# Two feed-forward stages as 64 slots, with eight quantiser chunks in the cross attention

## What was changed

Both feed-forward stages are written as one run of 64 slots (4 groups of 16 chunks) with 8 more slots at the end. Each engine has its list of slots; the loop over groups is gone. Weights come in 32 pieces of 128 x 512: six are turned ahead of the first slot, the others within slots 0 to 13, at most two a slot. The rows of the next group are turned within the slots of the group before, into a second buffer; the result of a group is turned back and normalised within the slots of the group after, one batch at a time, and stored batch by batch. y leaves PSUM on ScalarE instead of VectorE. The first weight loads of `fq_` are also started before the stage. In `fs_` the quantiser has two chunks instead of four and spreads their trials over GpSimd and VectorE; the cross attention has eight instead of six. The signals of the weight loads keep semaphores of their own, in the causal attention as well.

```diff
--- before.py
+++ after.py
+FFN_CHUNKS = 2
...
-        NC = 12 - NKV_CHUNKS
+        NC = 16 - NKV_CHUNKS - FFN_CHUNKS
...
-        w = weights(units)
...
-        g = Group(ph, ctx, G, src, src, dst, True, keys, bank[0:2])
-        b, N = g.bank, g.N
-        y = g.ybank = Bank(sem(f"{ph}_y"), sem(f"{ph}_y_free"), [("y", f) for f in range(KC)], bank[2:6])
...
-        qz = Quantiser(ph, ctx, t["L1_ffn_w_fc"], w_fc_q, 12, 4) if signed else None
...
+        N, BG = G * S, B // G
+        NS = HC * BG
+        NT = NS + 8
         parts = 1 if signed else 2
+        HR = 3
...
+        quarter = lambda n: raw[n // 4][:, n % 4 * 512:(n % 4 + 1) * 512]
+        if signed:
+            raw_piece = [quarter(n) for n in range(8)]
+            x = [sb(f"{ph}_x{n}", [S, D], F32, ctx)[:] for n in range(2)]
+            res = [sb(f"{ph}_res{n}", [S, D], F32, ctx)[:] for n in range(4)]
+            out_scale = sb(f"{ph}_out_scale", [P, KC], F32, ctx)
+        else:
+            raw_piece = [quarter(n) for n in (0, 1, 2, 3, 6, 7)]
+            x = [quarter(n)[0:S, :] for n in (4, 5)]
+            res = [quarter(n)[0:S, :] for n in range(4)]
+        PR, NC = len(raw_piece), FFN_CHUNKS if signed else 0
+        qz = Quantiser(ph, ctx, t["L1_ffn_w_fc"], w_fc_q, 16 - NC, NC, on_pool=True, depth=2, on_dve=QUANT_ON_DVE) if signed else None
+        h_bank, y_bank, tail_bank, aux_bank = bank[0:2], bank[2:6], bank[6], bank[7]
...
+        order = [("u", 0), ("u", 1)] + [("d", 0, r) for r in range(KC)]
+        pieces_in = {}
+        for m in range(HC):
+            own = ([("d", 1 + m // 4, m % 4)] if m < 12 else []) + ([("u", m + 2)] if m < 14 else [])
+            pieces_in[m] = [len(order) + k for k in range(len(own))]
+            order += own
+        NP = len(order)
+        number = {piece: k for k, piece in enumerate(order)}
+        bank_of_first = [bank[n] for n in (2, 3, 4, 5, 6, 7, 0, 1, 6, 7)]
+        cols = lambda j: slice(j * S, (j + 1) * S)
+        rows_of = lambda a, e: a.rearrange("(b t) d -> b t d", t=S)[e, :, :]
+        turns = {HC * (g - 1) + 5 + 2 * j: 4 * g + j for g in range(1, BG) for j in range(G)}
+        tails = {HC * (g + 1) + 4 + 2 * j: 4 * g + j for g in range(BG - 1) for j in range(G)}
+        tails.update({NS + 2 + j: 4 * (BG - 1) + j for j in range(G)})
+        last_tail = 4 * (BG - 1)
+        norms = {m + (2 if e < last_tail else 1): e for m, e in tails.items()}
...
+        def early():
+            for s_, n in old_raw:
+                sp.wait_ge(s_, n)
+            for m in range(PR):
+                load_piece(m)
+        def quant_at(m):
+            return 3 * m // 4 if 3 * m // 4 != 3 * (m - 1) // 4 else None
...
+                if m == HC:
+                    since(sp, w_done, NP - 1)
+                    for e in range(4):
+                        load_res(e)
+                for i in range(NC):
+                    if m == 32 * (i + 1):
+                        qz.store(i)
+                if m - 2 in norms and norms[m - 2] < last_tail:
+                    e = norms[m - 2]
+                    since(sp, out_in[e % 4], e // 4)
+                    load_res(e + 4)
+                if m - 1 in norms:
+                    e = norms[m - 1]
+                    since(sp, normed, e)
+                    sp.dma_start(rows_of(dst, e), res[e % 4]).then_inc(out_in[e % 4].sem, 16)
+                if m == NS - 8:
+                    load_next()
...
-            with pe.Fori(0, g.iters) as i:
-                g.turn_x(i)
-                g.x_ready(i)
-                for c in range(HC + 2):
-                    if c < HC:
-                        up(i, c)
-                    if c >= 2:
-                        down(i, c - 2)
-                g.tail_pe(i)
...
+            def up(m):
+                g, c = divmod(m, HC)
+                since(pe, activated, m - 2)
+                if g == 0:
+                    since(pe, w_done, number["u", c])
+                if c == 0:
+                    since(pe, x_lo, 4 * g + 3)
...
+            def down(m):
+                g, c = divmod(m, HC)
+                since(pe, h_lo, m)
+                if g == 0:
+                    since(pe, w_done, number["d", c // 4, 3])
                 for f in range(KC):
-                    key = ("y", f)
                     if c == 0:
-                        pe.wait_ge(y.free, y.at(i, key))
-                    ps, s_, n = y.of(key)[:, 0:N], slice(f * P, (f + 1) * P), c % ring
+                        since(pe, y_out, KC * (g - 1) + f)
...
+            for m in range(6):
+                turn_piece(m, bank_of_first[m])
+            for e in range(4):
+                if e >= 2:
+                    since(pe, w_done, 2 + e)
+                turn_x(e, bank_of_first[6 + e])
+            for m in range(NT):
+                if m < NS:
+                    up(m)
+                for k in pieces_in.get(m, []):
+                    if order[k][0] == "d":
+                        since(pe, w_done, max(n for n in range(k) if order[n][0] == "d"))
+                        since(pe, x_lo, 3)
+                        turn_piece(k, tail_bank)
+                    else:
+                        since(pe, w_done, max(n for n in range(k) if order[n][0] == "u"))
+                        since(pe, x_lo, max([3] + [e for n, e in turns.items() if n < m]))
+                        turn_piece(k, aux_bank)
+                if 2 <= m < NS + 2:
+                    down(m - 2)
+                if m in turns:
+                    e = turns[m]
+                    if e < 8:
+                        since(pe, w_done, max(n for k in range(m + 1) for n in pieces_in.get(k, [0])))
+                    since(pe, x_lo, e - 1)
+                    turn_x(e)
+                if m in tails:
+                    turn_back(tails[m])
...
+                since(act, scale_made, 0)
+            for m in range(NT):
+                if m < NS:
+                    since(act, up_full, m)
+                    since(act, h_lo, m - 2)
+                    if signed:
+                        nc.scalar.activation(v[m % 2][:], h_bank[m % 2][:, 0:N], ACT.Relu,
+                                             scale=small["us"][:, m % HC:m % HC + 1]).then_inc(activated.sem, 1)
+                    else:
+                        nc.scalar.activation(v[m % 2][:], h_bank[m % 2][:, 0:N], ACT.Relu).then_inc(activated.sem, 1)
                 if not signed:
-                    act.wait_ge(squared.sem, squared.at(i, c))
-                act.wait_ge(used.sem, used.at(i, c))
-                copy_hi(hh[c % ring][:], v2[c % 2][:]).then_inc(hhi.sem, 1)
-            with act.Fori(0, g.iters) as i:
-                g.x_hi(i)
-                for c in range(HC + 1):
-                    if signed and c:
-                        qz.square(i, c - 1)
-                    if c < HC:
-                        act.wait_ge(b.sem, b.at(i, ("h", c)))
-                        act.wait_ge(hlo.sem, hlo.at(i, c))
+                    for k in pieces_in.get(m, []):
+                        piece_hi(k, tail_bank if order[k][0] == "d" else aux_bank)
+                if m < NS:
+                    since(act, activated if signed else squared, m)
+                    g, c = divmod(m - HR, HC)
+                    if c < HC - 1:
+                        since(act, used, (HC - 1) * g + c)
+                    else:
+                        since(act, y_full, KC * g + KC - 1)
+                    copy_hi(hh[m % HR][:], v[m % 2][:]).then_inc(h_hi.sem, 1)
+                if signed:
+                    for k in pieces_in.get(m, []):
+                        piece_hi(k, tail_bank if order[k][0] == "d" else aux_bank)
+                if quant_at(m) is not None:
+                    for i in range(NC):
+                        if 0 <= quant_at(m) - 24 * i - 3 < 16:
+                            qz.square(i, quant_at(m) - 24 * i - 3)
+                if m % HC == 1 and m > HC:
+                    g = m // HC - 1
+                    for f in range(KC):
+                        since(act, y_full, KC * g + f)
+                        since(act, tail_turned, 4 * g - 1)
                         if signed:
-                            nc.scalar.activation(v[c % 2][:], b.of(("h", c))[:, 0:N], ACT.Relu,
-                                                 scale=small["us"][:, c:c + 1]).then_inc(b.free, 1)
+                            nc.scalar.activation(yT[:, f, :], y_bank[f][:, 0:N], ACT.Copy, scale=out_scale[:, f:f + 1])\
+                                .then_inc(y_out.sem, 1)
                         else:
-                            nc.scalar.activation(v[c % 2][:], b.of(("h", c))[:, 0:N], ACT.Relu).then_inc(b.free, 1)
-                    if signed and c < HC:
-                        act.wait_ge(b.free, b.given(i, ("h", c)))
-                        split(i, c)
-                    if not signed and c:
-                        split(i, c - 1)
```

(176 more changed lines are left out.)

120 lines of the change are left out of this document (58 added, 62 removed).

## The computation

```python
# layer 0 feed-forward
up_w = sign(up_weight); down_w = sign(down_weight)        # (2048, 512), (512, 2048)
hidden = relu(einsum('bsd,hd->bsh', x, up_w) * up_scale)
out = einsum('bsh,dh->bsd', hidden, down_w) * down_scale * output_scale
# layer 1 feed-forward
h = maximum(x @ mse_quant_dequant(w_fc).T, 0.0)           # w_fc (2048, 512)
out = (h * h) @ mse_quant_dequant(w_proj).T               # w_proj (512, 2048)
# mse_quant_dequant: blocks of 64; of 16 shrunken scales the one of least error
for s in linspace(0.4, 1.0, 16):
    scale = base * s
    err = sum((clip(round(wb / scale), -15, 15) * scale - wb) ** 2)
```

## The kernel as it stood

| what | value |
|---|---|
| median of 3 runs | 3420.49 us (3419.67 to 3423.7) |
| the profiled execution, time | 3424.33 us |
| the profiled execution, span | 3422.6 us |
| TensorE matmul busy | 2870.3 us (84%) |
| VectorE busy | 2186.4 us (64%) |
| ScalarE busy | 1663.6 us (49%) |
| GpSimd busy | 1454.3 us (42%) |
| granted TensorE clock, mean | 0.913 |

### Profiler output for the unedited kernel

How to read it: one execution, slowest core, us unless ns; L and a number is a source line. 1 busy time by engine, 2 the same in 40 slices (tenths; PEclk the granted TensorE clock), 3 DMA queues, 4 the chain that set the end, 5 groups by cost and what they waited for, 6 DMA issues and landing times. The chain is left out here.

```text
span 3422.6 us, 50078 instructions
## 1 busy us (share of the span) xinstructions
PE 2870.3 (84%) x16144; PEld 2552.0 (75%) x16144; DVE 2186.4 (64%) x4362; ACT 1663.6 (49%) x4231; POOL 1454.3 (42%) x1793
## 2 busy tenths in 40 slices
PE   5699999658999999967777799999999846659998
PEld 4588888647888888856766688888888835548898
DVE  3468887546878887753677476777676857653333
ACT  1156666306888777624333455566565523332211
POOL 0067777304666673110000477888878920000000
PEclk9899999768999999988988899999999967779999
DMA  3544555244333333323111312212111133330110
GB/s 127 185 140 149 156 153 168 89 121 137 113 110 108 110 104 115 107 64 109 35 35 47 119 53 92 76 37 84 58 62 52 39 103 92 93 130 17 29 30 28
DMA packets 217239, 314.16 MB, mean 92 GB/s; under 512 B 47554, under 2 KB 113190, under 8 KB 214918
## 3 DMA queue, kind: packets, MB, share of 16 engines
q1 hardware_dynamic: 217030, 311.57, 29.4%
HBM read 215.15 MB, written 96.37 MB: 91 GB/s over the span
## 5 line engine op out<-in xcount | busy, mean ns | idle before, releaser
L923 POOL TENSOR_TENSOR mh_quant_d<-mh_quant_a,mh_quant_d 128x512 f32<-128x512 f32 x208 | 277.2, 1333 | 17.4
L998 ACT ACTIVATE mh_quant_d<-mh_quant_d 128x512 f32<-128x512 f32 x256 | 159.8, 624 | 120.6 <-POOL mh_quant_d L923 120.6
L901 DVE TENSOR_REDUCE mh_quant_err<-mh_quant_d 128x8 f32<-128x512 f32 x256 | 173.5, 678 | 37.6 <-ACT mh_quant_d L998 35.8
L1643 PE MATMUL bank<-ga_eT,ga_v 128*128 128x400 f32 (+1 forms) x384 | 169.8, 524 | 25.9 <-DVE ga_zl L1829 25.8
L917 POOL TENSOR_SCALAR mh_quant_d<-mh_quant_a 128x512 f32<-128x512 f32 x208 | 133.0, 639 | 133.7 <-DVE mh_quant_err L901 84.0
L1600 PE MATMUL bank<-ga_xt,ga_wqh 128*128 128x400 f32 x512 | 177.1, 408 | 1.6 <-DVE ga_xt L163 1.6
L1793 ACT ACTIVATE ga_e<-ga_e,ga_nm 100x361 f32<-100x361 f32 x256 | 152.9, 597 | 36.7 <-DVE ga_nm L1888 35.1
L1916 POOL TENSOR_TENSOR ga_qrs<-ga_qms,minus_half 100x4 f32<-100x4 f32 x64 | 68.1, 1063 | 228.6 <-DVE ga_qms L1823 228.6
L2098 DVE TENSOR_TENSOR fq_v<-fq_v 128x400 f32<-128x400 f32 x64 | 36.8, 576 | 198.7 <-ACT fq_v L2071 198.7
L1882 DVE SCALAR_TENSOR_TENSOR ga_e<-bank,ga_qrs,ga_mask 100x361 f32<-100x361 f32 x256 | 151.3, 591 | 18.6 <-PE bank L169 17.5
L1789 ACT ACTIVATE ga_e<-ga_e,ga_rs 100x361 f32<-100x361 f32 x256 | 152.8, 597 | 17.4 <-DVE ga_rs L1870 17.4
(11 more groups left out here) (432 smaller groups left out, 10557.9 us busy)
## 6 DMA issues: line engine op xcount, KB each, us to landing
keys_turned<-kv_kt SPq DMA_DIRECT2D x16, 1448.0 KB, 5.9
ga_kt<-keys_turned SPq DMA_DIRECT2D x64, 362.0 KB, 3.0
ga_xt<-x_turned SPq DMA_DIRECT2D x48, 400.0 KB, 4.9
mh_xt<-x_turned SPq DMA_DIRECT2D x48, 400.0 KB, 4.5
qkv<-m_rows SPq DMA_DIRECT2D x16, 1000.0 KB
kv_rows<-qkv SPq DMA_DIRECT2D x50, 320.0 KB, 3.4
kv_ctx<-in_ctx SPq DMA_DIRECT2D x32, 256.0 KB, 5.1
values<-kv_v SPq DMA_DIRECT2D x16, 512.0 KB, 4.2
```

Source lines behind the costliest of these rows:

```text
L901: nc.vector.tensor_reduce(self.of(self.err, i)[:, s, :], self.error(i, s), AX, ALU.add).then_inc(self.summed.sem, 1)
L923: nc.gpsimd.tensor_tensor(e, a[:], e, ALU.subtract).then_inc(self.diff.sem, 1)
L998: nc.scalar.activation(self.error(i, s), self.error(i, s), ACT.Square).then_inc(self.squared.sem, 1)
L1643: last = nc.tensor.matmul(z_bank[:, 0:N], v[m % 3][0:kk, c, :], eT[m % 2][0:kk, c, :], start=c == 0, stop=c == 2, skip_group_check=True)
```

## Expected

It took TensorE's idling at seams and behind weight loads in both feed-forward stages as the bound. 3420 - 95 (first stage) - 42 (second stage) + 16 (cross attention) = about 3300 us, range 3272 to 3332.

## Timing with the edit

New time over old: 0.9577, so faster.

The kernel after takes 3275.31 us (median of 4 runs, 3273.54 to 3278.58) against 3420.08 us for the kernel before beside it: 0.9577 of it, with a 95% interval of 0.9561 to 0.9594. The forecast was 3300 us with a range of 3272 to 3332.

A forecast was written before the change was run, and what follows sets the result against it.

The forecast's parts named there:

- The seams between groups: Both feed-forward stages: TensorE idles there; first-stage groups take 74 to 75 us against 47 needed; slots would follow without draining.
- The weights ahead of the first group: Feed-forward stages: 43 and 45 us of weights alone; after, 6 of 32 pieces and four row blocks, some 13 us.
- 3.0 us for a slot: First feed-forward stage: 64 slots at 3.0 us each, within a stage of about 250 us against 349.
- First stage minus 95: First feed-forward stage: 13 + 64 x 3.0 + 18 + 8 + 20, about 250 us against 349, 5 given back.
- A piece was put at 0.7 us: Feed-forward stages: 26 weight pieces turn inside the first group, about 0.7 us each on TensorE, 18 us.
- The row turns and tails: First feed-forward stage: turning rows and finishing results beside the slots adds 8 us.
- The 5 us given back: First feed-forward stage: VectorE's normalising waits for a GpSimd also busy with trials, costing 5 us.
- Second stage minus 42: Second feed-forward stage: preamble minus 32, groups minus 34, pieces plus 18, end plus 5, about minus 42 us.
- four groups at 74 instead of 83 us: Second feed-forward stage: each of four groups falls from 83 to about 74 us, counted as minus 34.
- The step that failed: End of the second feed-forward stage: it would take 5 us more.
- Cross attention plus 16: Cross attention, last quarter: two more quantiser chunks cost about 8 us on 64 score units, about 8 on tail rows.
- The feared way to be slower: First stage: in-order waits stall slots to about 5.5 us, cross attention's tail by 40; 3450 us; slower 0.03.

## Review

### Why the prediction was right, and what it had wrong

The kernel went from 3420.08 to 3275.31 us because TensorE, which the feed-forward stages need for nearly all of their time, no longer stands in them: between the first and the last chunk of the first stage it is busy 206.29 of 209.00 us, after 222.56 of 272.80, and of the second 294.45 of 294.50, after 295.36 of 312.80. By the ends of the stages the first fell from 346.1 to 243.8 us and the second from 389.1 to 335.2; the cross attention gave 13.1 us back. The forecast was 3300 us, a gain of 120; the measured gain was 145, near the fast end of the range. Three things kept TensorE standing, and the change took away all three.

- **The seams between groups.** With the row turns and the tail work of the second stage put back at the group's end in the new kernel, and nothing else, it took 3324.56 us, 49 more, 16 for each of three seams. TensorE then had 18.93 us of work in 28, at a granted clock of 0.74 instead of 1.00. The prediction had the mechanism right. The old kernel's own seams were cheaper than these: its second stage took 29.3 us more between the first and the last chunk than the new kernel with no pieces among the slots (312.8 against 283.5), its first stage without the quantiser 26.3 us more (223.4 against 197.1), so 9 to 10 us for each seam; that is an estimate from different runs. In the first stage the seams were not put back alone.
- **The weights ahead of the first group.** The time from the last store of the stage before to the first matmul of the hidden layer fell from 48.2 to 19.3 us and from 51.9 to 19.9. The prediction had some 13 us left in the first stage, where it took 16.8 from the first piece on, and 32 us less in the second, which is what it was. With all 32 pieces ahead of the slots again the new kernel took 3294.16 us, 19 more.
- **A ring between VectorE and ScalarE in the first stage.** The prediction did not see it. It read the 74 to 75 us of a group against 47 us of matmuls as idle time at the seam. But 50.8 of them were 15 slots of 3.39 us, a pace that no seam sets: on VectorE the low part of the ReLU's result (what its rounding leaves over) and two steps of a quantiser trial, on ScalarE the square of that trial's error, the next ReLU and its rounding, six instructions that each waited for the one before, 3.43 us in a circle. The busy share hid it: TensorE showed 47.18 of these 50.80 us busy, though without the ring the same matmuls took 2.90 us a slot. With the square alone moved behind the rounding in the old kernel it took 3380.03 us, 41 less, the slots were 2.90 us apart, and the seam stayed at 23.8 us.

How much of the first stage belongs to which: the new order with the quantiser left as it was took 291.1 us there (3312.44 us in all), the old order without that quantiser 289.4 us (3364.75 us in all), both changes 243.8 us. So about half of the 102 us is the order of the work (46 to 55) and half the quantiser's place in it (47 to 57). That the prediction came out right in its sum for this stage was in part luck: it put 3.0 us for a slot, near the 2.90 measured, but that holds only without the ring, and it gave no reason why the new quantiser would break a ring that it had not seen.

The terms, beside what they were:

- First stage minus 95, measured minus 102.3. A slot was put at 3.0 us and took 2.90. A piece was put at 0.7 us of TensorE; without pieces in the slots the first stage's slots took 11.9 us less, 0.46 us for each of 26. The row turns and tails, put at 8 us, took about 14 with TensorE's idle time (209.0 less 63 slots of 2.90 and the 11.9 for the pieces, an estimate). The 5 us given back for normalising behind a busy GpSimd did not come: VectorE did wait 19.4 us for it in the stage, but TensorE, two slots behind, was idle for 2.7 us in all between the first and the last chunk.
- Second stage minus 42, measured minus 53.9. The forecast's terms add up to minus 43, and four groups at 74 instead of 83 us would be minus 36 where it has minus 34. The weights ahead were right (minus 32, measured 32.0). The groups without the pieces gained about 29 instead of 34 us. The pieces in the slots cost 11.0 us, not 18. The step that failed is the end: plus 5 was forecast, and from the last chunk's first matmul to the end it took 20.8 us instead of 24.4.
- Cross attention plus 16, measured plus 13.1, but not by the working given. The 100 us that the prediction took as free of trials, with 39 score units, held trials for 47 of them, and with trials all through it the kernel after still has 38. The larger loss is in the 100 us behind, among the tail rows, where 32 units ran after 36.
- The causal attention and memory between the two stages, whose work did not change, took 7.5 us less in the profiled execution; in those of the two kernels and the six experiments it ranged from 1133.5 to 1147.4 us, so the difference is within what the stretch varies by.

The feared way to be slower was that in-order waits between GpSimd, VectorE and ScalarE would stall every slot of the first stage. It did not come in the new kernel; a wait of that kind was at work in the old one. The new quantiser lets a trial travel from GpSimd over ScalarE to VectorE over four of its steps, so the chain of a slot does not wait for a trial, and ScalarE's regular wait there is for TensorE. That the lag and not the amount of work does this is shown for the old split only, by moving the square.

With the quantiser left on VectorE in the new order and the square moved, the kernel took 3291.34 us, 16 more than the kernel after: 27.5 us more in the first stage, 12.4 less up to the end of the cross attention. Of the 27.5 us, 18.0 are three waits of TensorE at group seams, where ScalarE's copy of y comes late because VectorE evaluates one quantiser chunk and prepares the next in a burst. What the other 9.5 are is open.

### What to carry to other kernels

When an inner loop keeps one period that no engine's busy time explains, follow the waits around: if engine A waits for B and B for A once a turn, add up the instructions on that circle, and if they give the period, move the side job (here the square) behind the work that the other engine waits for. Here that was worth 41 us of 3420 with no instruction removed, so it is worth looking for before work is moved to another engine. The loop over groups drained at every turn of it; written as one list of slots with the next group's inputs and the last group's outputs among the matmuls, TensorE went from 82% busy between first and last chunk of the first stage to 99%, with the ring gone as well. And a busy share can hide such a pace: TensorE looked nearly full with 47.18 of 50.80 us, and with the square moved the same 15 slots took 41.40.

### What the runs showed of the hardware

At a seam TensorE loses twice: it stands, and it starts slowly afterwards. In the old kernel the granted clock was 0.99 within a group and 0.68 over the seam behind it, so a good part of that stretch was at the lower of its two levels, 1.2 GHz; the first matmuls behind it took 0.54 us and came 0.33 us apart where later ones take 0.34 us and come 0.18 apart. The page "TensorE: Matmul & The Clock Gate" of the Trainium skill (section "What's actually happening") has the lower clock as the default that activity lifts; the trace agrees, with 0.68 after idle and 0.99 in a full group.

GpSimd's work stretches single VectorE instructions. The subtraction of the low part reads two tiles in SBUF. First the line of the old kernel, where GpSimd is all but idle in this stage, then that of the new one, where it runs trials (ns min/median/max):

```profile
L163 DVE TENSOR_TENSOR fs_hl<-fs_v,fs_hh x64: 574/575/579, 1592.6 to 1867.1; 128x400 fp32r<-128x400 f32 x64
```

```profile
L164 DVE TENSOR_TENSOR fs_hl<-fs_v,fs_hh x64: 541/576/1702, 1576.8 to 1783.2; 128x400 fp32r<-128x400 f32 x64
```

The median is the same, the longest three times as long, and 64 of them took 44.3 instead of 36.8 us. With the quantiser on VectorE in the new order the longest was 578 ns. The page "SBUF — State Buffer" of the Trainium skill (section "SBUF: two separate sides") says that a VectorE instruction with two inputs in SBUF and a GpSimd instruction that reads SBUF lock each other out for a whole instruction; the trace agrees: the six longest of the 64 each overlap one of GpSimd's subtractions, which last 1.29 us, and end 0.43 to 0.44 us behind its end. Here it cost little, as TensorE runs two slots behind: it waited 1.5 us in all for this tile in the stage.
